# Weight preparation of a two-layer macaron network: staged copies replaced by direct copies, gamma moved to the activations

## What was changed

w1_heavy and w2_heavy are now copied from the fp32 inputs straight into the packed bf16 scratch tensors, 32 DMAs each, issued by GpSimd one behind the other, on two semaphores. The SBUF staging, the intermediate tensor and the multiplication by gamma are gone from the preparation. In each FFN pass the transposed activations are multiplied by gamma in place on VectorE, in eight operations behind the light branch's first matmuls, and the heavy matmuls wait for that.

```diff
@@ -369,42 +369,15 @@
         b_.wait("v", tk_ztb)
         tk_zthc = b_.sig("v", E["v"].tensor_copy(out=F["ZTH"][:], in_=b_.ps[5][:, 0:1]))
         b_.ps_free[5] = tk_zthc
-        stg = SCRB.rearrange("p (h f) -> p h f", h=4)
-        tk_st1 = {}
-        b_.wait("g", tk_asm_store)
-        b_.wait("g", tk_gam)
-        for icx in range(IC):
-            sl = icx % 2
-            b_.wait("g", tk_st1.get(icx - 2))
-            tk_l = b_.dma("g", stg[:, sl, :], H["L1_ffn_w1_heavy"][ts(icx), :],
-                          sem=("wa" if sl == 0 else "wb"))
-            b_.wait("v", tk_l)
-            tk_sc2 = b_.sig("v", E["v"].tensor_scalar(out=stg[:, sl, :], in0=stg[:, sl, :],
-                                                      scalar1=F["GAMH"][:, icx:icx + 1],
-                                                      scalar2=None, op0=ALU.mult))
-            b_.wait("y", tk_sc2)
-            tk_st1[icx] = b_.dma("y", w1hp_h[icx], stg[:, sl, :], sem=("ta" if sl == 0 else "tb"))
-        tk_pk = {}
+        w1src = H["L1_ffn_w1_heavy"].rearrange("(ic p) hh -> p ic hh", p=128)
+        tk_pw1 = None
+        tk_pw2 = None
         for hc in range(32):
-            sl = 2 + hc % 2
-            b_.wait("g", tk_st1.get(IC - 2))
-            b_.wait("g", tk_st1.get(IC - 1))
-            b_.wait("g", tk_pk.get(hc - 2))
-            tk_l = b_.dma("g", stg[:, sl, 0:1024].rearrange("p (ic f) -> p ic f", ic=IC),
-                          w1hp_h.rearrange("ic p o -> p ic o")[:, :, hc * 128:(hc + 1) * 128],
-                          sem=("qa" if hc % 2 == 0 else "qb"))
-            b_.wait("y", tk_l)
-            tk_pk[hc] = b_.dma("y", w1pk_h[hc], stg[:, sl, 0:1024], sem=("ta" if hc % 2 == 0 else "tb"))
-        tk_w2 = {}
+            tk_pw1 = b_.dma("g", w1pk_h[hc].rearrange("p (ic f) -> p ic f", ic=IC),
+                            w1src[:, :, hc * 128:(hc + 1) * 128], sem="pw1",
+                            allow_slow_non_contiguous=True)
         for hc in range(32):
-            sl = hc % 2
-            b_.wait("g", tk_pk.get(30))
-            b_.wait("g", tk_pk.get(31))
-            b_.wait("g", tk_w2.get(hc - 2))
-            tk_l = b_.dma("g", stg[:, sl, 0:1024], H["L1_ffn_w2_heavy"][ts(hc), :],
-                          sem=("wa" if sl == 0 else "wb"))
-            b_.wait("y", tk_l)
-            tk_w2[hc] = b_.dma("y", w2hp_h[hc], stg[:, sl, 0:1024], sem=("ta" if sl == 0 else "tb"))
+            tk_pw2 = b_.dma("g", w2hp_h[hc], H["L1_ffn_w2_heavy"][ts(hc), :], sem="pw2")
 
         b_.dma("y", F["INBC"][:], H["L1_attn_in_b"].rearrange("(c p) -> p c", p=128), sem="m2",
                allow_slow_non_contiguous=True)
...
@@ -414,9 +387,8 @@
         tk_cw = b_.dma("y", F["CONVW"][:],
                        H["L1_attn_conv_w"].rearrange("(c p) one k -> p c (one k)", p=128),
                        sem="m2", allow_slow_non_contiguous=True)
-        b_.wait("g", tk_w2.get(30))
-        b_.wait("g", tk_w2.get(31))
         xw_stg = SCRB[0:32, 0:2048]
+        b_.wait("g", tk_asm_store)
         tk_xw = b_.dma("g", xw_stg, H["L1_attn_xp_w"][:], sem="m3")
         b_.waits("t", [tk_xw, tk_cw])
         for c in range(16):
...
@@ -1216,6 +1188,8 @@
     tk_rt = b_.dma("y", RTM[0:1, :], H["L1_ffn_routing_token"].rearrange("(u d) -> u d", u=1), sem="m2")
     b_.dma("g", B2L, H["L1_ffn_b2_light"].rearrange("(u d) -> u d", u=1), sem="m3")
     tk_b2 = b_.dma("g", B2H, H["L1_ffn_b2_heavy"].rearrange("(u d) -> u d", u=1), sem="m3")
+    b_.wait("g", tk_pw1)
+    b_.wait("g", tk_pw2)
     issue1()
     issue1()
     for _ in range(4):
...
@@ -1261,7 +1235,7 @@
     issue1()
     issue1()
 
-    cell = {"h1": None}
+    cell = {"h1": None, "mm1last": None}
 
     def u_mm1(oc, nb):
         bank_ = b_.ps[nb]
...
@@ -1271,6 +1245,7 @@
             mm = E["t"].matmul(bank_[:], W1L[:, icx, ts(oc)], LNXT[:, icx, slice(nb * 512, nb * 512 + 512)],
                                start=(icx == 0), stop=(icx == IC - 1))
         tk_mm = b_.sig("t", mm)
+        cell["mm1last"] = tk_mm
         b_.wait("v", tk_mm)
         tk_h1 = b_.sig("v", E["v"].tensor_copy(out=H1T[:, oc, slice(2048 + nb * 512, 2048 + nb * 512 + 512)],
                                                in_=bank_[:]))
...
@@ -1352,6 +1327,12 @@
                 in_=H1T[:, oc, slice(2048 + nb * 512, 2048 + nb * 512 + 512)],
                 func=AF.Gelu, bias=F["B1LC"][:, oc:oc + 1]))
     fillers.extend(fillers_mm2)
+    b_.wait("v", cell["mm1last"])
+    tk_gsc = None
+    for icx in range(IC):
+        tk_gsc = b_.seq("v", E["v"].tensor_scalar(out=LNXT[:, icx, :], in0=LNXT[:, icx, :],
+                                                  scalar1=F["GAMH"][:, icx:icx + 1],
+                                                  scalar2=None, op0=ALU.mult))
     b_.seq("v", E["v"].tensor_scalar(out=F["Z"][:], in0=F["SCO"][:], scalar1=F["ZTH"][:, 0:1],
                                      scalar2=None, op0=ALU.is_lt))
     b_.seq("v", E["v"].tensor_scalar(out=F["MASKB"][:], in0=F["SCO"][:], scalar1=0.0,
...
@@ -1493,6 +1474,7 @@
             bank = b_.ps[4 + hc % 2]
             b_.wait("t", b_.ps_free[4 + hc % 2])
             b_.wait("t", st1["ld"][sl])
+            b_.wait("t", tk_gsc)
             for icx in range(IC):
                 mm = E["t"].matmul(bank[:], W1PKs[sl][:, icx, :], LNXT[:, icx, gs],
                                    start=(icx == 0), stop=(icx == IC - 1))
```

More of the change, by code:

```diff
@@ L39, in __init__ @@
         dkeys = ["pp", "ppst", "wa", "wb", "xls", "sto", "mw", "m2", "m3", "m4", "qa", "qb", "ta", "tb",
-                 "ha", "hb", "hg", "hh"]
+                 "ha", "hb", "hg", "hh", "pw1", "pw2"]
         self.dsem = {k: ctx.enter_context(nc.semaphore(f"sd_{k}")) for k in dkeys}
@@ L505, in build @@
                 emit_l1ffn(b_, nc, H, X, LNXP, LNXT, SCRB, A, F, TMP16, IOTA, IOTA16,
-                           ONESC, ONESR, IDF, w1pk_h, w2hp_h)
+                           ONESC, ONESR, IDF, w1pk_h, w2hp_h, tk_pw1, tk_pw2)
                 n_done = 4
@@ L1148, with emit_l1ffn @@
 C_ROUTE = 0.1 * math.log(8.0)
-def emit_l1ffn(b_, nc, H, X, LNXP, LNXT, SCRB, A, F, TMP16, IOTA, IOTA16, ONESC, ONESR, IDF, w1pk_h, w2hp_h):
+def emit_l1ffn(b_, nc, H, X, LNXP, LNXT, SCRB, A, F, TMP16, IOTA, IOTA16, ONESC, ONESR, IDF, w1pk_h, w2hp_h, tk_pw1, tk_pw2):
     E = b_.e
```

## What the kernel has to compute

```python
def rms_norm(x, gamma):
    norm = jnp.linalg.norm(x, axis=-1, keepdims=True)
    normed = x / jnp.maximum(norm, 1e-12)
    return normed * x.shape[-1] ** 0.5 * gamma
def ffn(x, gamma, w1, b1, w2, b2):
    h = rms_norm(x, gamma)
    h = jax.nn.gelu(h @ w1 + b1, approximate=False)
    return h @ w2 + b2
...
light_out = ffn(x, gamma_light, w1_light, b1_light, w2_light, b2_light)    # hidden 512
sel_scores, sel_idx = coor_descent_route(x, routing_token, 1024)           # 50 iterations
routed_out = ffn(routed, gamma_heavy, w1_heavy, b1_heavy, w2_heavy, b2_heavy)  # hidden 4096
...
x = x + 0.5 * _L1_ffn_ref(_layernorm(x), ...)   # twice in layer 1, around the state-space block
```

## The kernel as it stood

| | us |
|---|---|
| time, median of 2 runs | 12617.5 (12541.18 to 12693.83) |
| profiled execution, its own time | 12192.18 |
| span of its slowest core | 12190.8 |
| TensorE busy in the span | 8363.1 (69%) |
| VectorE busy | 4137.0 (34%) |
| ScalarE busy | 2551.7 (21%) |
| GpSimd busy | 1187.2 (10%) |
| span of the cores of the first die | 12178.6 to 12190.8 |
| span of the cores of the second die | 12089.7 to 12100.8 |

### Its profile

One profiled execution on the slowest core, in us unless ns is written; L12 is line 12 of the kernel. 1 busy time (PEld: TensorE's weight loads), 2 busy tenths in 40 slices (PEclk: granted clock), 3 DMA queues, 4 the chain that ended last, 5 costly groups with the idle time before them and its releaser, 6 DMA issues.

```text
span 12190.8 us, 104910 instructions; the slowest of 8 cores (12089.7 to 12190.8 us)
## 1 busy us (share of the span) xinstructions
PE 8363.1 (69%) x32669; PEld 3251.0 (27%) x32669; DVE 4137.0 (34%) x8372; ACT 2551.7 (21%) x4311; POOL 1187.2 (10%) x2047
## 2 busy tenths in 40 slices
PE   1059657777698388543887966777779649754498
PEld 1024212222243133111333421222224313311133
DVE  1034224444444310553104412444444430155300
ACT  0010204434301111221111021444430111222111
POOL 0100010000000023000230010000000003300033
PEclk6569668888897589765898876888889759876587
DMA  6620361001010034000341054010100004300034
GB/s 128 151 82 28 49 85 7 6 6 7 9 42 25 2 97 119 20 19 2 100 137 70 21 80 56 6 7 6 11 18 35 19 0 126 94 21 16 0 116 128
DMA packets 381610, 595.11 MB, mean 49 GB/s; under 512 B 182068, under 2 KB 266228, under 8 KB 373912
## 3 DMA queue, kind: packets, MB, share of 16 engines
q0 software_dynamic: 345392, 508.21, 19.3%
q1 hardware_dynamic: 35688, 80.19, 2.0%
HBM read 672.32 MB, written 63.05 MB: 60 GB/s over the span
## 4 chain that ended last, share of the span: by engine, by line
PE 52%; DVE 18%; DMA 14%; issue 9%; ACT 6%; DVEq 1%; POOL 1%; ACTq 0%; SPq 0%; POOLq 0%; PEldq 0%; PEld 0%
PE ps L650 7%; PE ps L652 7%; PE ps L1497 7%; PE ps L994 4%; PE ps L1517 4%; DVE DPOOL L1028 4%; DMA LNXP<-w2hp_scr 3%; DMA LNXP<-L_attn_Wt 3%; PE ps L1085 3%; PE ps L1110 2%; DVE LNXP L1609 2%; ACT SCR L537 2%; PE ps L1271 2%; PE ps L1285 2%; PE ps L670 2%
## 5 line engine op out<-in xcount | busy, mean ns | idle before, releaser
L1092 ACT ACTIVATE SCR<-ps,NEGM 128x512 bf16<-128x512 f32 x2048 | 1251.3, 700 | 1531.5 <-PE ps L1085 1488.4
L650 PE MATMUL ps<-SCRB,LNXT 128*128 128x512 bf16 x4096 | 1557.5, 380 | 0.0
L652 PE MATMUL ps<-SCRB,LNXT 128*128 128x512 bf16 x4096 | 1557.3, 380 | 0.0
L1517 PE MATMUL ps<-LNXP,SCRB 128*128 128x512 bf16 x4096 | 1025.3, 398 | 122.8 <-DMA LNXP<-w2hp_scr 83.6
L1497 PE MATMUL ps<-LNXT,LNXP 128*128 128x512 bf16 x4096 | 939.1, 394 | 9.9 <-DMA LNXP<-w1pk_scr 9.9
L1085 PE MATMUL ps<-INFL 128*128 128x512 bf16 x2048 | 871.5, 447 | 55.2 <-ACT SCR L1092 51.2
L1110 PE MATMUL ps<-SCR,LNXP 128*65 128x512 bf16 x2048 | 870.7, 432 | 45.3 <-ACT SCR L1092 43.2
L537 ACT ACTIVATE SCR<-X 128x1024 bf16<-128x1024 f32 x192 | 202.8, 1056 | 3020.1 <-DVEq L95 1762.0
L1528 DVE SCALAR_TENSOR_TENSOR X<-ps,MASK,X 128x512 f32<-128x512 f32 x128 | 87.2, 745 | 2046.6 <-PE ps L1525 2046.6
L1503 ACT ACTIVATE SCRB<-ps,B1HC 128x512 bf16<-128x512 f32 x512 | 351.9, 687 | 1933.3 <-PE ps L1497 1933.3
L658 DVE SCALAR_TENSOR_TENSOR X<-ps,G,X 128x512 f32<-128x512 f32 x512 | 384.7, 751 | 1059.1 <-PE ps L652 1059.1
(11 more groups left out here) (357 smaller groups left out, 8303.7 us busy)
## 6 DMA issues: line engine op xcount, KB each, us to landing
LNXP<-w1pk_scr POOLq DMA_DIRECT2D x512, 256.0 KB, 2.9
LNXP<-w2hp_scr POOLq DMA_DIRECT2D x1024, 128.0 KB, 2.4
SCRB<-wet_scr POOLq DMA_DIRECT2D x32, 2048.0 KB, 8.1
LNXP<-L_attn_Wt POOLq DMA_DIRECT2D x128, 512.0 KB, 6.7
SCRB<-L_ffn_We POOLq DMA_DIRECT2D x8, 2048.0 KB, 23.9
wet_scr<-SCRB SPq DMA_DIRECT2D x8, 2048.0 KB, 10.6
X<-L_attn_x SPq DMA_DIRECT2D x8, 2048.0 KB, 18.9
LNXP<-inwt_scr POOLq DMA_DIRECT2D x64, 256.0 KB, 2.9
```

The costliest lines, as they stand in the source:

```text
L650: E["t"].matmul(b_.ps[bk0][:], LNXT[:, icx, ts(t)], we[:, icx, 0:512], start=(icx == 0), stop=(icx == IC - 1))
L652: mm = E["t"].matmul(b_.ps[bk1][:], LNXT[:, icx, ts(t)], we[:, icx, 512:1024], start=(icx == 0), stop=(icx == IC - 1))
L1092: tk_e = b_.sig("s", E["s"].activation(out=ATTS[j % 4], in_=b_.ps[SCB[j % 3]][:], func=AF.Exp, scale=0.0625, bias=A["NEGM"][:, 0:1]))
L1517: mm = E["t"].matmul(bank[:], HHT[:, hc, ts(tt)], W2BF[:, sl, 0:512], start=(hc == 0), stop=False)
```

## Measured

| | before | after |
|---|---|---|
| median of the timed executions, us | 12695.46 (14 runs) | 12267.84 (15 runs) |
| fastest execution, us | 12111.77 | 11992.89 |
| span of the profiled execution, us | 12190.8 | 12004.7 |

What follows compares the result with a forecast made beforehand. The preparation was taken as bound by DMA work and waiting, all on the path, with no compute engine mattering. 12,617 us less 125 us there plus 24 us for gamma gave about 12,520 us, range 12,410 to 12,680.

Steps and rivals of the forecast that it cites:

- the sum: Whole kernel: 12,617 us less 125 us won in weight preparation plus 24 us for gamma multiplies, about 12,520 us, 0.8% less.
- What bounds the preparation: Weight preparation before the first layer: no compute engine matters; 315 us of loads, stores and waits, 214 us of it DMA work.
- The size of the copies: Weight preparation: 64 direct copies of w1 and w2 queued without waits take 190 us instead of 315, so 125 us go.
- The w1 term: Direct w1 copy in the preparation: fp32 reading, 76 us, plus part of 54 us for the small pieces, once.
- The strongest rival: Direct copies in the preparation: 512-byte reads written as 256 bytes run slowly, 400 us, kernel 12,727 us; no separate chance given.
- The gamma multiplication: VectorE's serial routing chain in four FFN passes: 32 added multiplies of about 0.75 us, 24 us, part perhaps hidden behind Gelu.

## Afterwards

### Why the prediction was right

**The forecast.** The prediction was a gain of 0.8%, 12,520 us for a kernel measured at 12,617.5, and a chance of 0.92 that the change would stay within 2%. The ratio is 0.9877 (0.9842 to 0.9911), so the direction is right and the size a little low: 0.8% lies just outside the interval. Applied to 12,617.5 us, the ratio gives about 12,460 us, inside the stated range of 12,410 to 12,680. The measured median of 12,267.84 us lies below that range, but the level of a median says little here: the kernel before has a median of 12,617.5 us over its first two executions, 12,695.46 us over 14, and a fastest execution of 12,111.77 us. On dies at comparable granted clock the gain is 130 us, where the sum had 101 (125 won in the preparation, 24 lost to gamma). Both terms were on the cautious side, the first by some 17 us and the second by 14.

**What bounds the preparation: right, and the main cause of the outcome.** It was said that no compute engine matters in the preparation, and that two thirds of the 315 us are DMA work and the rest waiting. The measured gain comes from there. The first layer norm starts at 571.4 us in place of 713.0, 141.6 us earlier (139 to 155 us over two traces of each preparation). With the old staging and all its traffic kept, but a buffer for every piece so that no load waits for a store except once between the two passes over w1, it started at 616.4 us: removed waiting alone is worth 96.6 us, about two thirds. The other 45.0 us are mostly the shorter way of the data: on the cores read, the copies themselves took 315 us before, 206 us with the waiting removed, and 175 us as direct copies. The remaining 14 us are mostly a late start of the stretch behind them. The reverse test agrees: with the direct copies kept and each waited for, it started at 693.6 us, so that 122.2 of the 141.6 us were lost again. The DMA share tells the same: 0.52 to 0.88 before, 0.95 or more in both kernels that queue their transfers, 0.41 to 0.56 when every copy is waited for. A small part is neither: the first copy is issued 3 us earlier, at 269.5 in place of 272.6 us, since it no longer waits for the load of gamma.

The Trainium skill, page "DMA: Bandwidth & Descriptors", section "Anatomy of one DMA — SWDGE (gpsimd) path", puts about 2 us of fixed cost on each DMA and says that it "is dominated by completion latency, not setup latency". The runs agree with the size: the 122.2 us that 64 waits brought back are 1.9 us for each copy. Part of it is seen in the landing: a w2 copy landed after 3.8 us alone and cost 2.4 us in a full queue, a w1 copy 4.3 and 3.1 us; the rest goes by until the next one is issued. How much of the 1.9 us is completion, no run here shows.

**The size of the copies: mis-sized a little.** The two copies were put at 190 us and took 175 us on the core read (99 for w1, 76 for w2). The w1 term lay between 76 us of reading and 130 us with all the small pieces, and 99 us is inside; w2 had a bound of 84 us and took 76. By the medians of the eight cores, the time from the first copy to the first load of in_w fell by 134 us (323.0 to 188.7) where 125 stood in the sum, and the start of the layer norm moved by 141.6 us.

**The strongest rival: did not happen.** The prediction named 32,768 pieces read as 512 bytes and written to DRAM as 256, which might run far slower than into SBUF, and put 400 us for both copies; the kernel would have become slower from 291 us on (315 less the 24 of gamma). For the same number of bytes the w1 copies took 99 us and the w2 copies, in whole rows of 4 KB, 76 us: the small pieces cost a factor of 1.3 at most. Part of even that is not theirs, for SyncE's 12,512 small packets (11.2% of the DMA time from 271 to 384 us) ran at the same time as the w1 copies. The same page of the Trainium skill lists 512 bytes as the smallest transfer at line rate (section "Specifications") and gives a read-modify-write below it; where 512 bytes are read and 256 written, as here, all such penalties together are inside that factor of 1.3.

**The gamma multiplication: right sign, too large.** The prediction took half of 1286 ns plus a signal, 0.75 us for each of the 32 operations, 24 us in all, and left open how much hides behind the Gelu. One took 752 ns, and eight of them 6.8 us, so the operations themselves were sized right. But the stretch from the Gelu to the mask is only 0.8 to 2 us per pass longer than in a kernel that leaves the multiplications out: over all four passes they cost 6.3 us up to the mask and 10.0 us up to the heavy matmuls. The term was mis-sized because nothing was taken off for what hides: of the 27 us that the operations take, 17 to 21 are hidden. The timeline shows where. Before, from the start of the Gelu to TensorE's first light matmul behind it:

```profile
4228.21 0.23 DVE L1355 TENSOR_SCALAR Z<-SCO,ZTH 128x16 f32<-128x16 f32 x1 [0.41 <-ACT SCO L1345]
4229.41 9.89 ACT L1350 ACTIVATE SCRB<-SCRB,B1LC 128x512 bf16<-128x512 bf16 x16
4235.67 0.15 DVE L1407 TENSOR_TENSOR L1S<-L1S 1x1 f32<-1x1 f32 x1
4239.45 1.86 PE L1285 MATMUL ps<-LNXP,SCRB 128*128 128x512 bf16 x4 [5.43 <-ACT SCRB L1350]
4241.96 0.69 DVE L1291 SCALAR_TENSOR_TENSOR X<-ps,X 128x512 f32<-128x512 f32 x1 [6.14 <-PE ps L1288]
```

VectorE finished the first level of the threshold search at 4235.8 and then stood idle for 6.14 us, since its next operation needs matmuls that TensorE, idle for 5.43 us itself, could begin only when the Gelu was through, at 4239.45. After the change:

```profile
4094.55 6.77 DVE L1333 TENSOR_SCALAR LNXT<-LNXT,GAMH 128x2048 bf16<-128x2048 bf16 x8 [0.41 <-ACT SCO L1320]
4095.76 9.90 ACT L1325 ACTIVATE SCRB<-SCRB,B1LC 128x512 bf16<-128x512 bf16 x16
4101.43 0.23 DVE L1336 TENSOR_SCALAR Z<-SCO,ZTH 128x16 f32<-128x16 f32 x1
4107.27 1.87 PE L1260 MATMUL ps<-LNXP,SCRB 128*128 128x512 bf16 x4
4109.78 0.69 DVE L1266 SCALAR_TENSOR_TENSOR X<-ps,X 128x512 f32<-128x512 f32 x1 [0.73 <-PE ps L1263]
```

The multiplications fill that hole: VectorE's idle time before the light branch's addition fell from 6.14 to 0.73 us, 5.4 of the 6.8 us.

**Does the sum close?** The layer norm starts 139 to 155 us earlier and gamma takes back 10 us at most, which leaves 129 to 145 us; the spans of dies at comparable clock differ by 130 us. The one pair of profiled executions differs by less, 99 to 108 us, and its blocks show where: at the medians (cores 4 to 7 before, all eight after) the first attention block took 2051.6 us after the change against 2041.8 us before, and the second 2044.8 against 2037.8 us. The second is not the change's doing, for in another trace of the unchanged kernel before it took 2046.5 us. The first stays open: it took 2049.5 to 2051.6 us in all three kernels with direct copies, also without gamma and with every copy waited for, 2045.2 us with the staging kept, and 2041.8 and 2043.3 us in the two traces of before. That is 6 to 10 us, of which these runs do not show the cause. Another part is open too: with every copy waited for, the dies at comparable clock span 12125 us, 16 us more than the kernel before, though the layer norm starts 19 us earlier and gamma explains only 10 us.

### What to carry to other kernels

Before a rearrangement of data is rated, multiply its stretch by the DMA share: the product is an estimate of what the traffic costs (here 214 us of 315, and 206 us were measured with the same traffic queued), and the rest is waiting that goes away by queueing transfers, whether they are direct or staged. Here queueing alone gave 97 us and direct copies in place of staged ones another 45 us. Work moved onto a serial chain costs little if the chain later waits for something else: look for the first idle time behind the place where it goes in (here 6.14 us for 6.8 us of work, of which 1.6 to 2.5 us a pass were paid). And a single trace of each kernel can mislead by as much as a small effect: here one pair gave 99 to 108 us, and the spans of 32 dies gave 130 us.

### What the runs showed of the hardware

- A cast from fp32 to bf16 straight from DRAM to DRAM kept the DMA queues full: on core 6, with all eight cores copying at once, 32 copies of 256 KB (as written) in whole rows took 76 us, and 32 in pieces of 256 bytes 99 us, the latter beside 12,512 small packets of another queue.
- GpSimd issued 15 of these piecewise copies in 12.94 us and then paused for 37.56 us without a semaphore to wait for, issued 15 more and paused for 30.70 us; the whole-row copies behind them went out 32 at a stretch, in 15.71 us. The pauses came after the 15th and 30th copy on all eight cores, and the DMA work went on through them. What sets the number was not tried.
- A load queued behind the copies on the same queue waits for all of them: the load of xp_w landed 63.4 us after its issue, where it took 4.6 us before.
- The landing time of a queued DMA says nothing about its cost: 18.8 us for a w1 copy in the full queue, 4.3 us alone, and 3.1 us per copy by the length of the stretch.
